# A dense part computed once for all samples and set into PSUM ahead of each tile's sums

## The chip, the cores and the metric

The kernel runs on one core of a Trainium2 chip (TensorE = PE, VectorE = DVE, ScalarE = ACT, GpSimd = POOL, SyncE = SP). The metric is the device time of one execution in microseconds, less is better; the given time is the median of three runs. All arithmetic is float32, save for one small spreading of indices in bfloat16.

## The reference

A recommendation tower: 26 embedding lookups, two "CIN" layers, and a top network over them and 16 dense inputs.

```python
e = stack([tbl_f[ids[:, f]] for f in range(26)], axis=1)          # (512, 26, 32)
def _cin_layer(x_prev, x0, W, b):
    return einsum('bik,bjk,hij->bhk', x_prev, x0, W) + b[None, :, None]
x1 = _cin_layer(e, e, W1, b1)                                     # W1 (128, 26, 26)
x2 = _cin_layer(x1, e, W2, b2)                                    # W2 (128, 128, 26)
z = sum(concatenate([x1, x2], axis=1), axis=-1)                   # (512, 256)
h = concatenate([z, dense_ctx], axis=1)                           # (512, 272)
h = maximum(h @ W_top1 + b_top1, 0)                               # (512, 512)
h = maximum(h @ W_top2 + b_top2, 0)                               # (512, 256)
y = h @ W_top3                                                    # (512, 1)
```

The last 16 rows of `W_top1` meet `dense_ctx` alone; that product is "the dense part" of h1 below.

## The kernel before, in words

**Weights first, data after.** The two CIN layers are folded into sums over symmetric pairs and triples of fields. From W1 and W2 the kernel makes a weight table: TensorE transposes W2 (`w2`, line 828, seven groups of up to four 128x128 blocks, `W2T`), ScalarE copies them to `w2T` (389), TensorE multiplies them with the pair sums `S` (843, 15 slices `SLICES`, two PSUM places `p_f` in turn), ScalarE saves each slice (`save_f`, 409 to 416) to `wsym` and to a buffer `F`, VectorE adds the parts of `F` into `wsym` (`add`, 625, and `high_pairs`, 630), and TensorE transposes `wsym` into `WT` (960; copied out by ScalarE at 454 and VectorE at 774).

**Lookups.** GpSimd gathers rows by indirect DMA (303, 88 of them). Four fields with small tables are instead looked up on TensorE: `spread_over` (805) spreads the indices, VectorE makes one-hot matrices (525, `one_hot`), `look_up` (814) multiplies them with the table, and `choose` (533, 541) picks the row out of PSUM.

**Four tiles of 128 samples.** For each tile VectorE turns the rows to columns (`eT`, 580; 586 into PSUM) in five groups of fields and forms products of pairs (606), ScalarE spreads the columns into `e_diag` (`spread`, 322 and 325). TensorE then does eight turns (`TURNS`): a turn is eight matmul instructions of the first chunk (868) and eight of the second (876). ScalarE saves the first chunk (`save_first`, 333 and 335, semaphore `t_saved[0]`), VectorE the second (`save_second`, 760 to 764, `t_saved[1]`). Three DMAs by SP rearrange a part of it into `gmix`. Then `z_sums` (888): 32 slots of weights times `T` into `p_z2` (64 instructions), three more into `p_x`; ScalarE saves `z` (343, 345); `h1_sums` (918) adds `wt1`'s part into `p_h1` and `p_z2`; ScalarE saves h1 (354); `h2_sums` (930), `y_sums` (941).

**The order on each engine is the program's own.** While TensorE does tile t's sums, VectorE and ScalarE prepare tile t+1: ScalarE's order is spread of groups 0 to 2, `save_z`, spread of group 3, `save_h1`, spread of group 4, `save_h2`. VectorE begins tile t+1 after its last `save_second` of tile t.

**The dense part** is done tile by tile. `dense_rows` is the sixth DMA in SP's queue, behind idx, W2 and four tables; after slice 0 TensorE transposes it (851) and ScalarE copies it to `denseT` (394). `dense_part(t)` (896) puts four 128x128 products (eight instructions) into the banks of h1, with `start`, which also clears `p_z2`; it stands after tile t's last turn, ahead of `z_sums(t)`. `z_sums` waits for both `t_saved` first.

Two banks are shared in the region that is touched: `p_x` holds the looked-up rows of tiles 0 and 2.

Of the kernel before, what the change touches and what calls it, by code (L numbers as in the profile page):

```python
# [4 lines left out]
P = 128  # L5
# [91 lines left out]
def program(nc, ids, tables, dense, W1, b1, W2, b2, Wt1, bt1, Wt2, bt2, Wt3, y):  # L97
# [3 lines left out]
    with ctx:  # L101
# [14 lines left out]
        FK = FW - KEPT  # L116
        region1 = sb("region1", [P, max(FIELDS * FK, STEPS * PAIRS)])
        F = region1[:, 0:FIELDS * FK].rearrange("p (j n) -> p j n", n=FK)
# [51 lines left out]

        def ps_two(name):
            return ctx.enter_context(nc.psum_tensor(name, [P, 2, 512], f32))
# [20 lines left out]
        dense_t, dense_saved = sem("dense_t"), sem("dense_saved")  # L193
        w2t_done, w2t_saved = sem("w2t_done"), sem("w2t_saved")
# [56 lines left out]
        def _(sp):  # L251
# [5 lines left out]
            sp.dma_start(dense_rows[:, :, :], dense.rearrange("(p t) d -> p t d", t=TILES)).then_inc(dense_in, 16)  # L257
# [9 lines left out]
            sp.dma_start(wt1d[:, :], Wt1[2 * P:2 * P + DENSE, :]).then_inc(top_in, 16)  # L267
# [41 lines left out]
        def _(act):  # L309
            act.dma_start(w1[:, :, :], W1).then_inc(w1_in, 16)  # L310
            act.dma_start(S[:, 0:1], b1.unsqueeze(1), allow_slow_non_contiguous=True).then_inc(b1_in, 16)
            def spread(t, g):
# [3 lines left out]
                if g == 0:  # L316
                    if t < 2:
                        act.wait_ge(static_ready[t], 2)
# [49 lines left out]


# [6 lines left out]
            nc.scalar.copy(S[:, XU:SQ].rearrange("p (u a) -> p u a", a=A), pair_sum[:, A:FIELDS, 0:A]).then_inc(s_ready, 1)  # L376

# [13 lines left out]

            def save_dense():
                act.wait_ge(dense_t, 1)
                nc.scalar.copy(denseT[0:DENSE, :, :, :],
                               p_t[0][0][0:DENSE, :].rearrange("d (t q s) -> d t s q", t=TILES, q=QUADS)
                               ).then_inc(dense_saved, 1)

            def save_f(n):
# [16 lines left out]
                c0, c1 = (KEPT if j0 < A else XU), (FW if j0 >= TOP else FW0)  # L415
                nc.scalar.copy(F[:, j0:j1, c0 - KEPT:c1 - KEPT][:, ::-1, :], banks[:, :, c0:c1]).then_inc(f_saved, 1)  # L416
# [39 lines left out]
            for t in range(1, TILES):  # L456
# [9 lines left out]
                for k in range(1, TURNS):  # L466
                    save_first(t, k)
# [333 lines left out]
        def _(pe):  # L801
# [19 lines left out]
            for t in range(TILES):  # L821
                spread_over(t)
# [179 lines left out]
```

## Time and profile before

| what | us |
|---|---|
| median of three runs | 153.18 (153.02 to 153.47) |
| the profiled execution, its own time | 154.73 |
| its span, first to last instruction | 152.7 |
| TensorE busy in the span | 137.3 (90%) |
| TensorE weight loads, beside it | 124.8 (82%) |
| VectorE busy | 106.8 (70%) |
| ScalarE busy | 88.4 (58%) |
| GpSimd busy | 88.8 (58%) |

TensorE's granted clock is full in all 40 slices. The page gives the busy time of each engine, the chain that ended last followed back from the last instruction, and groups of instructions by line. The profiled execution's time lies 2.03 us above its span, and the median of the unprofiled runs 0.5 us above that span; differences of the span are taken as differences of the time.

### The profile page before, as it was taken

Reading aid. Unit: us, or ns where it says so; the run is one execution under the profiler, and the core shown is the slowest. Engines: PE = TensorE matmul, PEld = TensorE weight load, DVE = VectorE, ACT = ScalarE, POOL = GpSimd, SP = SyncE. Lnnn points to the kernel's source line nnn. Section 1 sums busy time; section 2 is a strip of 40 time slices with the busy share of each in tenths; the row PEclk is TensorE's granted clock in tenths of the full one; section 3 lists DMA queues with packets and bytes.
Section 4 is the critical chain, followed back from the end, with each engine's and each line's share of the span. In section 5 each row is a group of like instructions: output and inputs, shape, how many; then the busy total and the mean of one; then the engine's idle time right before and its main releaser. Section 6 shows DMA issues by size and latency. Waiting matters only on the chain.

```text
span 152.7 us, 3289 instructions
## 1 busy us (share of the span) xinstructions
PE 137.3 (90%) x1169; PEld 124.8 (82%) x1169; DVE 106.8 (70%) x397; ACT 88.4 (58%) x295; POOL 88.8 (58%) x96
## 2 busy tenths in 40 slices
PE   0259999598999997999999999999999999999993
PEld 0249757244899996998899999899999999999992
DVE  5899499789999899995256799635689925560010
ACT  3067469977868885929543395944358683430031
POOL 2587777777778877777777777777777200000000
PEclk9999999999999999999999999999999999999999
DMA  5952700001123002001110121010021000001000
GB/s 128 350 185 61 160 15 15 16 13 14 16 46 119 8 13 44 13 15 16 19 13 13 17 46 13 13 17 13 13 36 25 9 0 4 0 0 34 1 0 3
DMA packets 7350, 5.86 MB, mean 38 GB/s; under 512 B 3473, under 2 KB 6805, under 8 KB 7206
## 3 DMA queue, kind: packets, MB, share of 16 engines
q1 hardware_dynamic: 4230, 3.86, 8.8%
q0 software_dynamic: 2816, 1.45, 6.5%
q10 hardware_dynamic: 288, 0.35, 0.8%
q8 instruction: 9, 0.15, 0.4%
q14 instruction: 7, 0.06, 0.1%
HBM read 5.18 MB, written 0.00 MB: 34 GB/s over the span
## 4 chain that ended last, share of the span: by engine, by line
PE 63%; DVE 17%; ACT 9%; DMA 6%; issue 3%; SPq 0%; DVEq 0%; ACTq 0%
PE p_zh L888 19%; PE p_t L868 15%; PE p_t L876 8%; DVE region L625 7%; DMA region<-in_L_rec_W 6%; PE p_x L930 5%; ACT e_diag L325 4%; PE p_zh L896 3%; PE p_t L828 2%; DVE e_diag L476 2%; DVE rows L541 2%; PE p_x L888 2%; DVE pairs L606 2%; PE p_x L941 1%; PE p_t L843 1%
## 5 line engine op out<-in xcount | busy, mean ns | idle before, releaser
L303 POOL DMA_INDIRECT rows<-in_tbl,idx x88 | 87.9, 999 | 29.9 <-issue 26.5
L888 PE MATMUL p_zh<-region 124*128 124x128 f32 x256 | 29.6, 277 | 0.0
L888 PEld LDWEIGHTS p_zh<-region 124*128 124x128 f32 x256 | 28.9, 192 | 0.5
L325 ACT COPY e_diag<-eT 32x160 f32<-32x160 f32 (+2 forms) x80 | 28.6, 358 | 0.8
L333 ACT COPY region<-p_t 124x352 f32<-124x352 f32 x32 | 14.5, 452 | 20.7 <-PE p_t L868 19.8
L760 DVE COPY L<-p_t 74x208 f32<-74x208 f32 x24 | 8.9, 371 | 22.8 <-PE p_t L876 22.8
L868 PE MATMUL p_t<-e_diag,region 128*124 128x108 f32 x128 | 17.1, 277 | 0.0
L868 PE MATMUL p_t<-e_diag,pairs 128*124 128x108 f32 x128 | 17.0, 276 | 0.0
L868 PEld LDWEIGHTS p_t<-e_diag,region 128*124 128x124 f32 x128 | 15.1, 188 | 0.5 <-issue 0.4
L868 PEld LDWEIGHTS p_t<-e_diag,pairs 128*124 128x124 f32 x128 | 15.1, 188 | 0.3 <-issue 0.2
L606 DVE TENSOR_TENSOR region<-eT,p_w 128x288 f32<-128x288 f32 (+11 forms) x42 | 12.6, 366 | 0.4
L625 DVE TENSOR_TENSOR region<-region 128x35 f32<-128x35 f32 (+24 forms) x79 | 11.6, 225 | 0.1
L843 PE MATMUL p_zh<-S,region 128*128 128x352 f32 (+1 forms) x26 | 9.4, 482 | 2.0 <-ACT region L416 2.0
L876 PE MATMUL p_t<-e_diag,pairs 128*74 128x72 f32 x128 | 11.1, 229 | 0.0
L876 PE MATMUL p_t<-e_diag,region 128*74 128x72 f32 x128 | 11.1, 229 | 0.0
L876 PEld LDWEIGHTS p_t<-e_diag,region 128*74 128x74 f32 x128 | 10.2, 147 | 0.0
L876 PEld LDWEIGHTS p_t<-e_diag,pairs 128*74 128x74 f32 x128 | 10.2, 147 | 0.0
L843 PE MATMUL p_t<-S,region 128*128 128x352 f32 (+1 forms) x26 | 9.6, 482 | 0.6 <-ACT region L416 0.6
L343 ACT ACTIVATE z<-p_zh,bias_k 128x128 f32<-128x128 f32 x4 | 1.5, 368 | 14.1 <-PE p_zh L888 14.1
L843 PEld LDWEIGHTS p_zh<-S,region 128*128 128x128 f32 x26 | 4.5, 189 | 5.6 <-issue 4.2
L580 DVE STREAM_TRANSPOSE eT<-rows 128x160 f32<-128x160 f32 (+2 forms) x20 | 8.9, 487 | 0.2
L930 PE MATMUL p_x<-region 128*128 128x128 f32 x56 | 7.8, 282 | 0.8 <-ACT region L354 0.7
(118 smaller groups left out, 219.2 us busy)
## 6 DMA issues: line engine op xcount, KB each, us to landing
region<-in_L_rec_W SPq DMA_DIRECT2D x1, 1664.0 KB, 9.3
rows<-in_tbl,idx POOLq DMA_INDIRECT x88, 2.4
wt<-in_W_top SPq DMA_DIRECT2D x1, 512.0 KB
region<-in_W_top SPq DMA_DIRECT2D x1, 512.0 KB
region<-in_tbl SPq DMA_DIRECT2D x4, 125.0 KB
w<-in_L_rec_W ACTq DMA_DIRECT2D x1, 338.0 KB, 3.8
gmix<-L SPq DMA_DIRECT2D x4, 56.0 KB
gmix<-L SPq DMA_DIRECT2D x4, 30.0 KB
```

The source lines that it names most:

```text
L303: pool.indirect_dma_start(rows[:, t, f * EMB:(f + 1) * EMB], None, tables[f], bass.IndirectOffsetOnAxis(ap=idx[:, t, f:f + 1], axis=0),).t ...
L325: last = nc.scalar.copy(e_diag[t % 2][part, :, q, slot(f0):slot(f1)], eT[part, :, f0:f1])
L333: nc.scalar.copy(T[0:ROWS0, t % 2, 0:LONG, cols].rearrange("p s (b q) -> p s b q", q=QUADS), sums[0:ROWS0, 0:LONG, :, :])
L580: nc.vector.transpose(eT[:, :, f0:f1].rearrange("p b f -> p f b"), rows[:, t, f0 * EMB:f1 * EMB].rearrange("p (f k) -> p f k", k=EMB)).the ...
L606: last = nc.vector.tensor_tensor(pairs[t % 2][:, :, r:r + a1 - a0], eT[:, :, a0:a1], own.to_broadcast([P, STEPS, a1 - a0]), ALU.mult)
L625: return nc.vector.tensor_tensor(dst, dst, src, ALU.add)
L760: nc.vector.tensor_copy(L[0:ROWS1, :, cols].rearrange("p s (b q) -> p s b q", q=QUADS), sums[0:ROWS1, A - CUT:SINGLES1, :, :])
L843: last = nc.tensor.matmul(p_f[n % 2][:, j1 - 1 - j, 0:width], w2T[:, j, :], S[:, 0:width], start=True, stop=True)
L868: last = nc.tensor.matmul(p_t[0][k % 2][0:ROWS0, b * w:(b + 1) * w].rearrange("p (q j) -> p q j", q=QUADS), pairs[t % 2][:, s, 0:ROWS0], e ...
L876: last = nc.tensor.matmul(p_t[1][k % 2][0:ROWS1, b * w:(b + 1) * w].rearrange("p (q j) -> p q j", q=QUADS), pairs[t % 2][:, s, ROWS0:PAIRS ...
L888: last = nc.tensor.matmul(out, w, x, start=(n == 0 and not cleared), stop=(n == len(terms) - 1), skip_group_check=cleared)
L930: last = nc.tensor.matmul(h2_sum(t, c), wt2[:, k, c * P:(c + 1) * P], h1[:, k, :], start=(k == 0 and (c == 0 or t == LAST)), stop=(k == TO ...
```

## The change

1. `dense_rows` and `wt1d` leave SP's queue and are issued on ScalarE's queue, as second and third DMA, between `w1` and the 512-byte load of b1 into `S`.
2. TensorE begins with the transposes of `dense_rows` (into `p_x`); ScalarE begins with the copy to `denseT`. Then TensorE computes the dense part of all 512 samples as four products of 16x128 by 16x512, with `spread_over(0)` and `(1)` ahead of the last and `(2)`, `(3)` behind it; only then come W2's transposes. ScalarE keeps the products in a new SBUF tile `seeds` (`keep_dense`, two copies ahead of the copies to `S` and two behind). `seeds[:, :, 2, :]` is zeroed by VectorE.
3. Ahead of each tile's `z_sums` the seeds are copied into `p_h1` and `p_z2`: for tile 0 by VectorE (two copies, after `choose(3)`), for later tiles by ScalarE after the save of turn 3. The matmuls add to them with `start=False`. `dense_part` is gone.
4. `z_sums` waits for `t_saved[0]` alone, runs the slots below `LONG` = 22, waits for `t_saved[1]`, and runs the rest.
5. `look_up(2)` goes to `p_z2` rather than `p_x`, and waits for `f_saved` 14 rather than for `chosen_ready`; look-ups use `start` only for the first block. The transposes of `wsym` wait for `rows_ready` 2, not 3.
6. VectorE's order at the start: `first_sums` now ahead of `split_rows`; the ones of `e_diag[0]` (`diag_ones`, 482) move behind `first_weights`, and those of `e_diag[1]` are strewn between the additions into `wsym`.
7. `F` becomes `F_low` and `F_high`, packed closer; the same elements are copied and added.

```diff
-        F = region1[:, 0:FIELDS * FK].rearrange("p (j n) -> p j n", n=FK)
+        F_low = region1[:, 0:A * LOW].rearrange("p (j n) -> p j n", n=LOW)
+        F_high = region1[:, A * LOW:A * LOW + NB * HIGH_F].rearrange("p (j n) -> p j n", n=HIGH_F)
...
+        seeds = sb("seeds", [P, TILES, 1 + TOP1 // P, P])
...
+        p_dense = [p_t[0][0], p_t[0][1], p_w, p_x]
-        p_over, p_rows = p_t[1] + [p_z2, p_h1], [p_x, p_w, p_x, p_h1]
+        p_over, p_rows = p_t[1] + [p_z2, p_h1], [p_x, p_w, p_z2, p_h1]
...
-            sp.dma_start(dense_rows[:, :, :], dense.rearrange("(p t) d -> p t d", t=TILES)).then_inc(dense_in, 16)
...
-            sp.dma_start(wt1d[:, :], Wt1[2 * P:2 * P + DENSE, :]).then_inc(top_in, 16)
...
             act.dma_start(w1[:, :, :], W1).then_inc(w1_in, 16)
+            act.dma_start(dense_rows[:, :, :], dense.rearrange("(p t) d -> p t d", t=TILES)).then_inc(dense_in, 16)
+            act.dma_start(wt1d[:, :], Wt1[2 * P:2 * P + DENSE, :]).then_inc(wt1d_in, 16)
             act.dma_start(S[:, 0:1], b1.unsqueeze(1), allow_slow_non_contiguous=True).then_inc(b1_in, 16)
...
+            act.wait_ge(dense_t, 1)
+            nc.scalar.copy(denseT[0:DENSE, :, :, :],
+                           p_x[0:DENSE, :].rearrange("d (t q s) -> d t s q", t=TILES, q=QUADS)).then_inc(dense_saved, 1)
+
+            def keep_dense(c):
+                act.wait_ge(dense_done, c + 1)
+                nc.scalar.copy(seeds[:, :, c if c < 2 else c + 1, :],
+                               p_dense[c][:, :].rearrange("p (t n) -> p t n", t=TILES)).then_inc(dense_kept, 1)
+
+            keep_dense(0)
+            keep_dense(1)
...
+            keep_dense(2)
+            keep_dense(3)
...
             for n in range(len(SLICES)):
                 save_f(n)
-                if n == 0:
-                    save_dense()
...
                     save_first(t, k)
+                    if k == 3:
+                        act.wait_ge(h1_saved, 4 * t)
+                        nc.scalar.copy(p_h1[:, 0:2 * P], seeds[:, t, 0:2, :].rearrange("p c n -> p (c n)"))
+                        nc.scalar.copy(p_z2[:, 0:3 * P], seeds[:, t, 2:5, :].rearrange("p c n -> p (c n)")
+                                       ).then_inc(seeded, 1)
...
+            nc.vector.memset(seeds[:, :, 2, :], 0.0).then_inc(seed_zero, 1)
...
             top_fields()
+            diag_ones(1, 0)
...
             pairs_static(1)
-            diag_ones(1)
             choose(2)
             choose(3)
+            dve.wait_ge(rows_ready, TILES)
+            nc.vector.tensor_copy(p_z2[:, 0:3 * P], seeds[:, 0, 2:5, :].rearrange("p c n -> p (c n)"))
+            nc.vector.tensor_copy(p_h1[:, 0:2 * P], seeds[:, 0, 0:2, :].rearrange("p c n -> p (c n)")
+                                  ).then_inc(seeded_first, 1)
...
             pe.wait_ge(ident_ready, 1)
-            pe.wait_ge(ident_b_ready, 1)
-            pe.wait_ge(over_ready, 1)
+            pe.wait_ge(dense_in, 16)
             for t in range(TILES):
-                spread_over(t)
+                last = nc.tensor.matmul(p_x[0:DENSE, t * P:(t + 1) * P], dense_rows[:, t, :], ident[:, :],
+                                        start=True, stop=True)
+            last.then_inc(dense_t, 1)
+            pe.wait_ge(dense_saved, 1)
+            pe.wait_ge(wt1d_in, 16)
+            for c in range(TOP1 // P):
+
+                nc.tensor.matmul(p_dense[c][:, :], wt1d[:, c * P:(c + 1) * P],
+                                 denseT[:, :, :, :].rearrange("d t s q -> d (t s q)"), start=True, stop=True
+                                 ).then_inc(dense_done, 1)
+                if c == 2:
+                    pe.wait_ge(ident_b_ready, 1)
+                    pe.wait_ge(over_ready, 1)
+                    spread_over(0)
+                    spread_over(1)
+            spread_over(2)
+            spread_over(3)
             pe.wait_ge(w2_in, 16)
             for i, (j0, j1) in enumerate(W2T):
                 if i >= 4:
                     pe.wait_ge(w2t_saved, i - 3)
+                else:
+                    pe.wait_ge(dense_kept, i + 1)
...
             def z_sums(t):
-                for chunk in (0, 1):
-                    pe.wait_ge(t_saved[chunk], TURNS * (t + 1))
+                pe.wait_ge(t_saved[0], TURNS * (t + 1))
                 if t:
                     pe.wait_ge(y_saved, t)
                     pe.wait_ge(z_saved, 2 * t)
+                    pe.wait_ge(seeded, t)
+                else:
+                    pe.wait_ge(seeded_first, 1)
+
+                for s in range(SLOTS):
+                    if s == LONG:
+                        pe.wait_ge(t_saved[1], TURNS * (t + 1))
+                    if s != Z1_ONE:
+                        last = nc.tensor.matmul(p_z2[:, 0:P], WT[0:ROWS0, s, :], T[0:ROWS0, t % 2, s, :],
+                                                start=False, stop=(s == SLOTS - 1), skip_group_check=True)
+                last.then_inc(z2_done, 1)
...
-            dense_part(0)
...
-                    dense_part(t + 1)
```

## Rows read from the trace of the kernel before

**Rows 1.** The chain that ended last, in time: start us, us, what.

```profile
1.22 9.26 DMA region<-in_L_rec_W
15.55 1.79 PE p_x L814 x16
17.34 0.70 PE p_t L843 x2
18.04 0.98 PE p_t L851 x8
30.89 0.70 issue
```

**Rows 2.** DMA issues: KB each, us from issue to landing.

```profile
S<-in_L_rec_b ACTq DMA_DIRECT2D x1, 0.5 KB, 7.0
w<-in_L_rec_W ACTq DMA_DIRECT2D x1, 338.0 KB, 3.8
dense_rows<-in_dense_ctx SPq DMA_DIRECT2D x1, 32.0 KB, 9.3
```

**Rows 3.** DMA queues from 4.5 to 8 us: packets, MB, share of 16 engines.

```profile
q1 hardware_dynamic: 102, 1.36, 91.8%
q10 hardware_dynamic: 41, 0.00, 0.7%
```

**Rows 4.** Timeline, start of the kernel: start us, us, engine, line, shapes, idle before.

```profile
1.16 0.45 ACTq L311 DMA_DIRECT2D S<-in_L_rec_b  x1
6.79 1.08 PE L805 MATMUL p_t<-ident_b,over 128*125 128x128 bf16 x8 [6.79 <-DVE over L511]
7.67 1.06 PE L805 MATMUL p_zh<-ident_b,over 128*125 128x128 bf16 x8
17.47 0.69 DVE L533 TENSOR_TENSOR chosen<-p_x,which 128x512 f32<-128x512 f32 x1 [2.03 <-PE p_x L814]
19.05 0.57 ACT L394 COPY denseT<-p_t 16x512 f32<-16x512 f32 x1 [0.32 <-PE p_t L851]
29.84 1.05 DVE L630 TENSOR_TENSOR region<-region 128x126 f32<-128x126 f32 x3 [0.93 <-ACT region L416]
```

**Rows 5.** Timeline from the weight table's end to tile 0's sums.

```profile
51.97 0.88 DVE L482 MEMSET e_diag<- 32x64 f32 x4
57.54 0.68 DVE L774 COPY region<-p_w 124x512 f32<-124x512 f32 x1
58.14 0.67 DVE L774 COPY region<-p_t 124x512 f32<-124x512 f32 x1
58.27 0.65 PE L960 MATMUL p_w<-ident,region 128*124 128x128 f32 x4 [1.04 <-DVE region L774]
60.16 0.48 ACT L454 COPY region<-p_t 124x384 f32<-124x384 f32 x1 [0.18 <-PE p_t L960]
```

**Rows 6.** The chain again, around the start of two z_sums.

```profile
61.20 7.34 PE p_zh L888 x64
...
85.58 1.08 PE p_zh L896 x8
86.67 7.34 PE p_zh L888 x64
```

**Rows 7.** Timeline, tile 1's last turns, its sums, and tile 2's preparation.

```profile
82.24 0.45 ACT L333 COPY region<-p_t 124x352 f32<-124x352 f32 x1 [0.86 <-PE p_t L868]
...
85.44 0.22 ACT L335 COPY region<-p_t 64x80 f32<-64x80 f32 x1
86.17 0.33 DVE L764 COPY region<-p_t 64x176 f32<-64x176 f32 x1
...
93.90 0.47 DVE L580 STREAM_TRANSPOSE eT<-rows 128x160 f32<-128x160 f32 x1
94.98 1.40 ACT L325 COPY e_diag<-eT 32x160 f32<-32x160 f32 x4
96.41 1.14 ACT L354 ACTIVATE region<-p_zh,bias 128x128 f32<-128x128 f32 x4
```

More of the change, by code:

```diff
@@ L476, in diag_zeros, with diag_ones @@
                 nc.vector.memset(e_diag[n][:, :, :, :], 0.0).then_inc(diag_zero[n], 1)
-            def diag_ones(n):
+            def diag_ones(n, q):
                 dve.wait_ge(diag_zero[n], 1)
-                for q in range(QUADS):
-                    last = nc.vector.memset(e_diag[n][q * EMB:(q + 1) * EMB, :, q, 0:COLS:COLS - 1], 1.0)
-                last.then_inc(static_ready[n], 1)
+                nc.vector.memset(e_diag[n][q * EMB:(q + 1) * EMB, :, q, 0:COLS:COLS - 1], 1.0).then_inc(static_ready[n], 1)
             def pairs_static(n):
@@ L571, in _ @@
             first_weights()
+            for q in range(QUADS):
+                diag_ones(0, q)
             dve.wait_ge(which_ready, 1)
@@ L738, in _ @@
             own_high_rows(CUT, A)
+            diag_ones(1, 1)
             middle_second()
+            diag_ones(1, 2)
             low_pairs_first(4, CUT)
@@ L742, in _ @@
             dve.wait_ge(low_first, 1)
+            diag_ones(1, 3)
             low_pairs_second()
@@ L845, in _ @@
                 last.then_inc(f_done, 1)
-                if n == 0:
-                    pe.wait_ge(dense_in, 16)
-                    pe.wait_ge(w2t_saved, 5)
-                    for t in range(TILES):
-                        last = nc.tensor.matmul(p_t[0][0][0:DENSE, t * P:(t + 1) * P], dense_rows[:, t, :], ident[:, :],
-                                                start=True, stop=True)
-                    last.then_inc(dense_t, 1)
                 if n == 4:
@@ L884, in first_turn, with weighted @@
                 turn(t, 0)
-            def weighted(out, terms, cleared=False):
+            def weighted(out, terms):
                 for n, (w, x) in enumerate(terms):
-                    last = nc.tensor.matmul(out, w, x, start=(n == 0 and not cleared), stop=(n == len(terms) - 1),
-                                            skip_group_check=cleared)
-                return last
-            def dense_part(t):
-                if t:
-                    pe.wait_ge(h1_saved, 4 * t)
-                for c in range(TOP1 // P):
-                    nc.tensor.matmul(h1_sum(c), wt1d[:, c * P:(c + 1) * P],
-                                     denseT[:, t, :, :].rearrange("d s q -> d (s q)"),
-                                     start=(c % 2 == 0), stop=False, skip_group_check=True)
+                    last = nc.tensor.matmul(out, w, x, start=(n == 0), stop=(n == len(terms) - 1))
+                return last
             def z_sums(t):
-                for chunk in (0, 1):
-                    pe.wait_ge(t_saved[chunk], TURNS * (t + 1))
+                pe.wait_ge(t_saved[0], TURNS * (t + 1))
                 if t:
```

47 lines of the change are left out of this document (22 added, 25 removed).

## The prediction, made before the changed kernel was run

> **What bounds the kernel now.** I read the chain in order of time first, then the timeline around each place that the diff touches, then the DMA views. The chain has three parts. From the start to 10.5 us it is W2's DMA (1.22 + 9.26 = 10.48), and TensorE's transposes of W2 start 0.05 later; from there TensorE is busy through `look_up(0)`, which ends at 17.34, and goes on with slice 0, the transposes of the dense rows and slice 1 [rows 1]. The reader is to see that VectorE hangs on this: `choose(0)` started at 17.47, after 2.03 us of idleness that TensorE ended [rows 4]. From there VectorE has 0.93 us of idleness, ended by ScalarE's save of a slice [rows 4], and 0.70 us that no view explains [rows 1]; after that it runs without a gap to the copies of `WT` at 57.54, and TensorE waits for these [rows 5]. So in this part a late start of W2's transposes is passed on nearly whole, and VectorE's own work is on the path. From 61.2 us TensorE sets the time, except between `z` and `h2`, where ScalarE's spread of group 3 and its save of h1 stand in the chain's way [rows 7].
>
> **The dense part taken off each tile.** `dense_part` cost 1.08 us on the path ahead of `z_sums` [rows 6]. It also covered the wait for `t_saved[1]`, which came at 86.17 + 0.33 = 86.50 [rows 7]; that is why the split wait matters. Now the first 21 slots need only ScalarE's save, done at 85.44 + 0.22 = 85.66 [rows 7]. z2 can start at about 85.70 instead of 86.67 [rows 6], 0.97 earlier; I take 0.1 off for a TensorE that starts after a short idle time, so 0.87. The slots behind `LONG` come 21/32 of 7.34 = 4.8 us later, long after `t_saved[1]`. The three `gmix` transfers are issued where they were and their consumer had never waited; it comes 0.9 us earlier, which I take as still covered (bound: all of the 0.87 lost on the last tile).
>
> For tiles 1 and 2 the 0.87 does not arrive whole. ScalarE's spread of group 3 began at 94.98, right behind the save of z; it needs VectorE's transpose, done at 93.90 + 0.47 = 94.37 [rows 7]. VectorE is not moved forward, since it begins after the last `save_second`. The spread can begin at 94.41, 0.57 earlier, and the save of h1 behind it (96.41) moves by as much [rows 7]. The other tile's rows give 0.61. So the three tiles give 0.57 + 0.61 + 0.87 = 2.05 us; bounds 1.4 and 2.7 (the last without a hold anywhere and no restart cost).
>
> **ScalarE's seed copies** sit after turn 3's save. Each turn leaves ScalarE 0.86 us idle [rows 7]. VectorE's copies of 512 columns followed one another in 0.60 [rows 5] and ScalarE's copy of 384 columns took 0.48 [rows 5], so 384 + 256 columns take some 0.8. They fit, and PSUM has two places for the turns: nothing. If that cover were gone: 0.8 a tile.
>
> **Tile 0.** VectorE's two seed copies come after `choose(3)`, on its path to 57.54: 640 columns at 0.60 per 512 is 0.75, with a start and the wait for its own last reduction 0.9 (bounds 0.65 and 1.1). In exchange `dense_part(0)` goes: z2 started at 61.20 [rows 6], and the last copy of `WT` ended at 60.16 + 0.48 = 60.64 [rows 5], so 0.45 comes back. Spreading out the four `diag_ones(1)`, which took 0.88 together [rows 5] though each writes only 64 columns, saves something between 0 and 0.5; I take 0.2. Tile 0 together: 0.9 - 0.45 - 0.2 = +0.25.
>
> **The start.** Here lies the question. TensorE now begins with work that needs `dense_rows`, and every transpose of W2 stands behind it. Work to be done between the landing and W2's transposes:
> - transposes of the dense rows, 0.98 [rows 1], with a start about 1.05;
> - ScalarE's copy, 0.57 [rows 4], with two hand-overs 0.65;
> - four products of 512 columns. Two instructions of 415 columns took 0.70 [rows 1], so two of 512 take 0.86, four products 3.45;
> - four `spread_over`. Eight of their instructions follow in 7.67 - 6.79 = 0.88 [rows 4], so 1.77; they were done before W2 arrived and are now in the same row.
>
> Sum 6.9 us. To be hidden it must start at 3.6, before `w1` itself lands (0.74 + 3.8 = 4.5) [rows 2].
>
> When does `dense_rows` land? It takes the place in ScalarE's queue that b1's load had, issued at 1.16 [rows 4], with as many rows, 128. That one landed 7.0 us after issue, at 8.16 [rows 2]. The reason is in [rows 3]: q10 is ScalarE's queue, and from 4.5 to 8 us its 41 last small packets trickle through between the 102 large ones of q1, which is W2 (91.8% of the engines' time; 13 KB each). The dense packets are larger (256 bytes against 4) but as many. I take 8.2. `wt1d`, a few packets behind, is needed only 1.7 us later. Then W2's transposes start at 8.2 + 6.9 = 15.1 instead of 10.5: D = 4.6 us late. ScalarE's two `keep_dense`, the 18 copies to `S`, two more and the copies to `wsym` run beside TensorE and end before the first group of W2 must be saved; the one-hots and `s_ready_dve` come later too but before slice 0.
>
> What of D arrives: VectorE's path takes up 0.93, leaving 3.7; the path by the slices gets back the 0.98 of the dense transposes, which no longer stand between slices 0 and 1 [rows 1], leaving 3.65. So +3.7 at 29.84 [rows 4]. If the unexplained 0.70 also gives way, 3.0.
>
> The Trainium skill (DMA: Bandwidth & Descriptors, section Queues, rings and completion order) says that a DMA engine takes turns between queues by whole packets of some 9 to 17 descriptors. By that a queue's nine small entries per engine would go in one turn, and the dense rows would be in soon after `w1`: that is the early rival below. In [rows 3] b1's packets go singly instead, which speaks against it.
>
> **The other moves.** `look_up(2)` waited for a free bank and now waits for the 14th saved slice, which comes at the same place; the transposes of `wsym` wait for fewer rows; `F` has the same copies; the zeroing of the seeds and VectorE's new order lie in the time in which it would wait for `look_up(0)`. Nothing for all of these; the cover is VectorE's 2.03 us of idleness [rows 4], which grows by D.
>
> **Sum.** +3.7 + 0.25 - 2.05 = +1.9. The profiled span of 152.7 becomes 154.6 (its own time 154.73 becomes 156.6), and the median 153.18 becomes 155.1. Less than 0.3% either way (0.46 us) is about what a measurement of this kernel cannot tell from no change.
>
> **Rivals.**
> - *The dense rows land early*, with `w1`, at 4.6. Then W2's transposes start at 11.6, D = 1.1, of which 0.2 is left after VectorE's slack: 0.2 + 0.25 - 2.05 = -1.6, 151.6 us. For it: `w1` took 3.8 and of the 144 small packets that b1's load would make (one a row, one more for each engine) all but 41 had gone by 4.5 [rows 3]. Against it: the seven-microsecond landing of the row that stood in the same place, and a DMA is complete only with its last packet. The tiles' gain decides as soon as D is under about 2.9, that is a landing before 6.4. Chance 0.20.
> - *In between*, a landing from 5.5 to 7.3: D of 1.9 to 3.9, the time from 152.3 to 154.3. Chance 0.13; most of it within or above no change.
> - *`wt1d` becomes the wait.* It stands behind the dense rows, and the dense rows themselves took 9.3 us when they stood behind others in SP's queue [rows 2]. If it lands at 11 rather than before 9.9, D grows by 1.1: 156.2. Chance 0.10.
> - *Seed copies delay the turns*, 0.3 to 0.8 a tile on top of the forecast: 156 to 157.5. Against it the 0.86 of idleness. Chance 0.05.
> - *The forecast*, landing at 8 to 8.5: 0.52. Its own range is 154.1 (the 0.70 gives way, the ones save 0.5) to 156.0 (seed copies 1.1, the tiles give only 1.6).
>
> Range 152.0 to 156.3: it leaves out most of the early rival and the slow end of the last. Faster: the early rival and a small part of the one between, 0.24. Same 0.06. Slower 0.70.
>
> **What the profile after would show.** TensorE's first transposes of W2 near 15.1 us, not 10.5, with the dense transposes near 8.2 ended by a wait for the DMA, and `dense_rows` at about 7.0 us to landing. `choose(0)` near 22.1. The first z2 near 65.2. In the tiles, `z_sums` 0.1 us behind ScalarE's last save; from tile 0's z2 to tile 1's 24.5 us instead of 25.47 (86.67 - 61.20), and 24.9 to the next; after the last tile's turns nothing in between. The prediction is wrong if `dense_rows` lands before 6.4, if the 3.7 is absorbed between 17 and 57 us by something that I count as tight, or if the seeds' copies or the split wait cost TensorE more than they free.

## The result, and the profile after

The changed kernel took 164.27 us (median of 10 runs, 161.46 to 165.30) against 153.29 us for the kernel before in the same comparison (10 runs, 153.02 to 154.13). The ratio is 1.0623, 95% interval 1.0581 to 1.0664; it takes only the faster executions of each kernel, as do the ratios in the table below, and so lies under the 1.072 that the two medians give. The forecast was 155.1 us, 152.0 to 156.3: the direction was right and the size outside the range, +11.0 us for a forecast of +1.9. The profiled execution took 160.24 us, with a span of 158.4 (before: 154.73 and 152.7). Its mean granted TensorE clock was 0.998; of the twelve executions of this kernel on that chip two had 0.998 or 0.999 and spans of 158.4 and 159.6, four had 0.989 and 161.1 to 161.7, and six had 0.979 and 162.2 to 163.5. That spread is part of the answer.

The chain in order of time, start of the kernel (start us, us, what); it answers to [rows 1]:

```profile
1.16 6.38 DMA dense_rows<-in_dense_ctx
...
7.67 1.88 PE p_x L851 x8
...
9.58 0.58 ACT denseT L377
...
10.21 3.78 PE p_t L858 x4
13.98 1.71 PE p_w L858 x2
15.69 1.04 PE p_t L833 x8
16.73 2.00 PE p_x L858 x2
18.73 1.05 PE p_zh L833 x8
19.78 1.71 PE p_t L875 x8
```

The chain no longer begins with W2's DMA but with `dense_rows`, and TensorE stands in it without a break from 10.21 on: two products took 3.78 us, the third 1.71, the fourth 2.00, with the spreads between them. W2's first transposes start 0.2 earlier on the timeline than in the chain, at 19.57, instead of 15.1 (forecast) and 10.53 (before).

The timeline of TensorE around those transposes (start us, us, engine, line, shapes, idle before), and VectorE behind them:

```profile
19.57 1.92 PE L875 MATMUL p_t<-ident,region 128*128 128x128 f32 x8
21.28 0.68 PE L875 MATMUL p_w<-ident,region 128*128 128x128 f32 x4
...
22.25 1.09 PE L875 MATMUL p_t<-ident,region 128*128 128x128 f32 x8
...
23.41 1.95 PE L843 MATMUL p_x<-region 125*128 125x128 f32 x16
```

```profile
25.49 0.69 DVE L548 TENSOR_TENSOR chosen<-p_x,which 128x512 f32<-128x512 f32 x1 [0.90 <-PE p_x L843]
38.66 3.04 DVE L497 MEMSET e_diag<- 128x3584 f32 x1 [0.70 <-issue]
63.91 0.56 DVE L777 COPY p_zh<-seeds 128x384 f32<-128x384 f32 x1
64.38 0.42 DVE L778 COPY p_zh<-seeds 128x256 f32<-128x256 f32 x1
65.63 0.67 DVE L802 COPY region<-p_w 124x512 f32<-124x512 f32 x1
```

Eight transposes of 128 columns take 1.09 at 22.25, once the clock is up, and eight took 1.92 at 19.57. `choose(0)` comes at 25.49, 8.02 later than the 17.47 of [rows 4]. The large memset (before at 31.59) is 7.07 later, so VectorE absorbed 0.95. The seeds' two copies then take 0.9 (63.91 to 64.80), and the first copy of `WT` is at 65.63, 8.09 later than in [rows 5].

TensorE where tile 0's sums begin (answers to [rows 5, 6]), and then the starts of z2 for tiles 1 and 2:

```profile
66.36 0.65 PE L997 MATMUL p_w<-ident,region 128*124 128x128 f32 x4 [2.28 <-DVE region L802]
...
69.01 7.16 PE L944 MATMUL p_zh<-region 124*128 124x128 f32 x62 [0.79 <-ACT region L470]
...
93.54 7.41 PE L944 MATMUL p_zh<-region 124*128 124x128 f32 x64
...
118.39 7.41 PE L944 MATMUL p_zh<-region 124*128 124x128 f32 x64
```

z2 of tile 0 is 7.81 later than before (61.20, [rows 6]; in the timeline, where the end of the dense part overlaps it, 61.13). Tile 0 to tile 1 takes 24.53 and the next 24.85, where 24.5 and 24.9 were forecast. The last z2, at 143.25, is 5.66 later than before (137.59), and 158.4 - 152.7 = 5.7. The sum of this one execution is then: start and VectorE up to the memset +7.07, seeds and the rest of tile 0's table +1.02, the dense part of tile 0 gone -0.28, the three tiles -2.15.

TensorE's wait for VectorE ahead of the last `WT` transposes has grown from 1.04 [rows 5] to 2.28.

ScalarE at tile 1's last turns (answers to [rows 7]):

```profile
87.22 0.45 ACT L340 COPY region<-p_t 124x352 f32<-124x352 f32 x1 [0.86 <-PE p_t L908]
...
87.68 0.38 ACT L486 COPY p_zh<-seeds 128x256 f32<-128x256 f32 x1
87.99 0.48 ACT L487 COPY p_zh<-seeds 128x384 f32<-128x384 f32 x1
88.64 0.45 ACT L340 COPY region<-p_t 124x352 f32<-124x352 f32 x1 [0.18 <-PE p_t L908]
```

The two seed copies fall into the idle 0.86, of which 0.18 is left, and the turns keep their distance of 1.42.

### The profile page after: what moved, and what is told of

Read it like the earlier page. It is cut to its first block, busy times and chain, and to the rows that moved or that the text cites. A ratio compares the mean times of both kernels' runs of the same rounds, so it can differ in the third digit from the quotient of the medians.

```text
span 158.4 us, 3255 instructions
## 1 busy us (share of the span) xinstructions
PE 140.2 (89%) x1145; PEld 122.7 (77%) x1145; DVE 108.4 (68%) x400; ACT 92.3 (58%) x305; POOL 89.5 (57%) x96
## 4 chain that ended last, share of the span: by engine, by line
PE 51%; DVE 33%; ACT 5%; issue 5%; DMA 4%; ACTq 0%; DVEq 0%
PE p_t L908 14%; PE p_zh L944 9%; DVE pairs L627 8%; PE p_t L916 8%; DVE region L646 7%; PE p_x L968 5%; DMA dense_rows<-in_dense_ctx 4%; DVE eT L601 3%; DVE region L627 3%; DVE rows L556 3%; ACT e_diag L332 2%; PE p_t L858 2%; DVE e_diag L497 2%; DVE chosen L548 2%; PE p_t L875 2%
## 5 line engine op out<-in xcount | busy, mean ns | idle before, releaser
L908 PEld LDWEIGHTS p_t<-e_diag,region 128*124 128x124 f32 x128 | 15.1, 188 | 0.5 <-issue 0.4
L908 PEld LDWEIGHTS p_t<-e_diag,pairs 128*124 128x124 f32 x128 | 15.1, 188 | 0.3 <-issue 0.2
L851 PE MATMUL p_x<-ident,dense_rows 128*16 128x128 f32 x8 | 1.9, 411 | 7.7 <-DMA dense_rows<-in_dense_ctx 7.7
```

Of the source, the lines that this page charges most:

```text
L908: last = nc.tensor.matmul(p_t[0][k % 2][0:ROWS0, b * w:(b + 1) * w].rearrange("p (q j) -> p q j", q=QUADS), pairs[t % 2][:, s, 0:ROWS0], e ...
```

## The experiments

Thirteen runs on several chips, each beside the kernel before on the same chip. "First z2" is the start (us) of tile 0's z2 in the timeline of the profiled execution, which is one execution and can be a long one: 61.13 in the kernel before and 69.01 in the changed kernel. Diffs are against the changed kernel unless said.

| kernel | median us | before, same chip | ratio (95%) | first z2 |
|---|---|---|---|---|
| e1_same | 164.62 | 153.30 | 1.0747 (1.0674 to 1.0820) | 70.75 |
| e2_warm | 160.26 | 153.30 | none: 4 runs, 156.64 to 162.80 | 67.29 |
| e3_first | 159.99 | 153.30 | 1.0467 (1.0392 to 1.0541) | 67.40 |
| e4_no_dense | 152.81 | 153.30 | 0.9921 (0.9874 to 0.9968) | 60.71 |
| e5_fill | 161.98 | 153.34 | 1.0583 (1.0542 to 1.0625) | 68.82 |
| e6_before | 155.95 | 153.34 | none: 2 runs, 153.25 and 158.65 | 60.76 |
| e7_before_warm | 153.48 | 153.34 | 0.9996 (0.9966 to 1.0025) | 59.80 |
| e8_no_dense_fill | 151.53 | 153.34 | 0.9877 (0.9855 to 0.9900) | 60.21 |
| e9_moved | 153.30 | 154.33 | 0.9947 (0.9901 to 0.9992) | 61.08 |
| e10_no_split | 155.82 | 154.33 | 1.0108 (1.0062 to 1.0155) | 62.43 |
| e11_first_fill | 155.74 | 154.33 | 1.0126 (1.0078 to 1.0173) | 65.62 |
| e12_hot | 161.74 | 155.46 | 1.0413 (1.0370 to 1.0455) | 70.28 |
| e13_moved2 | 154.80 | 155.46 | 0.9872 (0.9815 to 0.9930) | 60.41 |

The theory after the first profile: the dense part runs at TensorE's lower clock and pushes W2's transposes back by some 10 us. Its rival: the rise comes from the tiles' side (seeds, packed `F`, split wait), or from the landing of the dense rows.

**e1_same**, the changed kernel unaltered.

> The changed kernel itself, unaltered, beside the runs of the kernel before on the same chip. What is on the table: its profiled execution had a span of 158.4 us, but its other runs took 161 to 165 us, and the longer they are, the lower their mean granted clock (0.998 at a span of 158.4, 0.989 at 161.1 to 161.7, 0.979 at 162.2 to 163.5). Theory C (TensorE's clock): TensorE stands still until the dense rows land and then runs the whole dense part at the lower of its two levels, and how long it stays there differs from run to run; runs spread over 158 to 164 us of span again, and the first transposes of W2 start near 19.8 us wherever the record falls. Rival R (the operations themselves): products of 16 rows by 512 columns take 1.7 us each whatever the clock; then the times would not spread and the clock would have nothing to do with it.

Its profiled execution is one of the longer kind, span 162.1. Windows of 2 us (window, us, then busy us and count of PE, PEld, DVE, ACT, POOL, granted clock, DMA share, GB/s):

```profile
66.00:68.00 2.00, 0.74 (x7) 0.74 (x8) 1.84 (x5) 0.00 (x0) 1.61 (x2) 1.00 0.23 47
68.00:70.00 2.00, 2.00 (x11) 1.62 (x9) 1.22 (x2) 0.59 (x1) 1.48 (x2) 0.51 0.14 14
...
```

```profile
67.26 0.65 PE L997 MATMUL p_w<-ident,region 128*124 128x128 f32 x4 [2.23 <-DVE region L802]
...
70.75 9.34 PE L944 MATMUL p_zh<-region 124*128 124x128 f32 x64 [0.72 <-ACT region L470]
```

The second fence is TensorE's timeline. The granted clock goes to 0.5, which is 1.2 GHz of 2.4, less than a microsecond behind the idle 2.23, and z2 takes 9.34 instead of 7.38 to 7.41. More of W2's transposes ran at the lower level too (21.13 and 21.98: 1.06 each for four, where the first profile has 0.68 and 0.62), and `look_up(0)` started at 24.36, 0.95 later than in the first profile. The account closes: z2 starts 1.74 later and lasts 1.96 longer, 3.70 together, and 162.1 - 158.4 = 3.7. So there are two losses, one at the start and one in the middle.

**e2_warm**: TensorE is given work until the dense rows land.

```diff
             pe.wait_ge(ident_ready, 1)
+            for _ in range(18):
+                nc.tensor.matmul(p_h1[:, 0:P], ident[:, :], ident[:, :], start=True, stop=True)
             pe.wait_ge(dense_in, 16)
```

> The changed kernel with 18 products of the identity with itself (128 x 128, float32) put ahead of TensorE's wait for the dense rows, into a bank that nothing uses yet; the result is the same. They fill about the time from 1.5 to 7.5 us. Theory C: the transposes of the dense rows then take 1.0 us for eight instructions (1.88 in the changed kernel), the four products 0.86 us each (1.7), W2's transposes start near 14.8 us instead of 19.8, the span is 153 to 154.5 us, and the spread between runs is gone. Rival R: the products stay at 1.7 us and the span at 158 or more.

```profile
8.26 1.05 PE L853 MATMUL p_x<-ident,dense_rows 128*16 128x128 f32 x8
9.97 1.98 PE L860 MATMUL p_t<-denseT,wt1d 16*128 16x512 f32 x4 [0.66 <-ACT denseT L377]
11.79 1.02 PE L860 MATMUL p_w<-denseT,wt1d 16*128 16x512 f32 x2
...
13.34 1.78 PE L860 MATMUL p_x<-denseT,wt1d 16*128 16x512 f32 x2
...
15.97 1.92 PE L877 MATMUL p_t<-ident,region 128*128 128x128 f32 x8
```

The same instructions, in TensorE's timeline: transposes 1.05 instead of 1.88, two products 1.98 instead of 3.78. W2's transposes come 3.6 earlier, at 15.97. So it was the clock, and not the shape, that doubled these instructions. But the fourth product takes 1.78 again and the transposes of W2 1.92: the level fell inside the dense part (the windows record 1.00 until 12 us and 0.50 from 14 to 20). The middle loss stayed (z2 took 9.48). So the kernel was not repaired: a span of 153 to 154.5 without spread was expected, and the four were 154.8 to 161.0.

**e3_first**: `dense_rows` and `wt1d` issued ahead of `w1`.

```diff
-            act.dma_start(w1[:, :, :], W1).then_inc(w1_in, 16)
             act.dma_start(dense_rows[:, :, :], ...).then_inc(dense_in, 16)
             act.dma_start(wt1d[:, :], ...).then_inc(wt1d_in, 16)
+            act.dma_start(w1[:, :, :], W1).then_inc(w1_in, 16)
```

> The changed kernel with the loads of the dense rows and of the dense part's weights issued ahead of w1 on ScalarE's queue. Landing theory: the rows land near 4.5 us (idx, first in SP's queue, took 3.7 us) instead of 7.5, and all of TensorE's start moves forward by 3: W2's transposes start near 16.8, span 155.4 us, still at the lower clock; w1 comes a few tenths later, which costs nothing. Rival: small packets beside W2 land near 7.5 wherever they stand; span 158.4.

`dense_rows` landed 2.0 after issue instead of 6.4, but `w1` took 8.0 instead of 3.5, and in VectorE's order the sums of `w1` stand ahead of `split_rows`, which makes the indices (`over`) that the spreads need: TensorE waited 1.51 for them, until 12.35. The products still took 3.78 for two, and W2's transposes started at 16.28. The landing 4.8 earlier bought 3.3. The middle loss was here too, only shorter: behind an idle 2.30 four transposes took 1.11 instead of 0.65, and the record is back at 1.00 before z2, which took 7.38. The mean clock of this execution was 0.989, against 0.979 in e1_same.

**e4_no_dense**: the dense part is left out. ScalarE writes zeros into the seeds once; the products, their transposes and copies are gone; everything on the tiles' side stays.

```diff
-            for c in range(TOP1 // P):
-                nc.tensor.matmul(p_dense[c][:, :], wt1d[:, c * P:(c + 1) * P], ...)
+            nc.scalar.activation(seeds..., ident..., ACT.Copy, scale=0.0).then_inc(dense_kept, 1)
```

> The dense part is left out altogether: no transposes of the dense rows, no products; ScalarE writes zeros into all seeds in its idle time near 3 us. Everything else of the change stays (seed copies, split wait, strewn ones), so this shows what the tiles gain when the start costs nothing. By the prediction's terms: -2.05 us for three tiles, +0.25 at tile 0 (in the profile of the changed kernel it rather looks like +0.8): span 150.9 to 151.5, against 152.7 of the kernel before. Rival: the seeds and the split wait gain less than that once the start doesn't lag, since VectorE, not TensorE, bounds the tiles; then 152 or more.

Spans of 149.5 to 149.8 at a clock of 1.0, and 151.0 to 152.4 at 0.989 or 0.978. The tiles' side thus makes the kernel faster, and the whole loss of the start belongs to the dense part. The middle loss is here without it: z2 of 9.67, begun at a clock of 0.50, behind an idle 2.38. So it belongs to the tiles' side.

**e5_fill**: TensorE is given products inside that idle time.

```diff
             for i in range(WT_BANKS):
+                if i == 5:
+                    pe.wait_ge(t_saved[0], TURNS)
+                    for _ in range(8):
+                        nc.tensor.matmul(p_t[0][1][:, 0:P], ident[:, :], ident[:, :], start=True, stop=True)
```

> The changed kernel with eight products of the identity with itself put into TensorE's wait for VectorE's copies of WT (2.2 to 2.3 us long in all runs so far, 1.04 in the kernel before), into a bank that is free there; the result is the same. Theory M (a second loss of clock in the middle): in the runs with a mean clock of 0.979 the granted clock is 0.5 for about seven us around the first tile's z sums (64 matmuls take 9.3 us instead of 7.4), since TensorE stood still before; with the wait filled the clock stays at 1 there, every run's span is 157.5 to 158.8 us, and the spread between runs is gone. Rival: the low clock there comes from something else (the chip, the data), and the runs spread over 158 to 164 us as before.

```profile
63.74 1.95 PE L997 MATMUL p_t<-ident 128*128 128x128 f32 x16
66.20 0.65 PE L1001 MATMUL p_w<-ident,region 128*124 128x128 f32 x4 [0.52 <-DVE region L802]
```

In TensorE's timeline the idle 2.28 is now 0.52, and the mean clock was 0.998 to 1.0 in all four executions, with spans of 158.3 to 161.0. The middle loss is gone in every run. What is left, 7 to 10 us above the kernel before's usual 151.3, must lie elsewhere. The 7 of the profiled execution (158.3) are the start; the three others had 159.8 to 161.0 at a recorded clock of 1.0, where 157.5 to 158.8 was expected, and have no trace, so what lengthened them is not shown.

**e6_before**, the kernel before again, and **e7_before_warm**, with products ahead of its own start (12 ahead of the spreads, 2 behind them).

> The kernel before, unaltered, for a second profile. In the runs beside the first experiments its span was 151.2 to 151.4 us, 1.4 less than in the profiled execution of the prediction, 152.7. Expected: W2 lands 1.4 us earlier than the 10.48 us of that execution, as it does in all traces of the changed kernel (7.3 to 7.7 us after issue instead of 9.3), and everything behind it moves with it. Rival: W2 lands where it did, and the difference is elsewhere.

> The kernel before with 12 products of the identity with itself ahead of TensorE's first work and two behind the spreading of the indices, while it waits for W2. Theory C: W2's transposes then run at the higher clock from the first on (26 in 3.0 us instead of 5.0), and the span falls by 1 to 1.5 us, to about 150; VectorE's 0.9 us of slack takes nothing from this since it starts earlier too. Rival: the gathers or VectorE bound the start as soon as TensorE is faster; then 151 still.

TensorE's timeline of e6 first, then that of e7:

```profile
9.39 1.98 PE L828 MATMUL p_t<-ident,region 128*128 128x128 f32 x8 [0.58 <-DMA region<-in_L_rec_W]
...
14.04 1.95 PE L814 MATMUL p_x<-region 125*128 125x128 f32 x16
```

```profile
9.30 1.19 PE L832 MATMUL p_t<-ident,region 128*128 128x128 f32 x8 [0.73 <-DMA region<-in_L_rec_W]
...
13.63 2.02 PE L814 MATMUL p_x<-region 125*128 125x128 f32 x16 [0.28 <-ACT region L389]
```

The kernel before also ran its first eight transposes at the lower level, 1.98 against 1.19. With the higher level TensorE waits for ScalarE's saves instead, `look_up(0)` comes only 0.41 earlier, and the time doesn't change: the fall of 1 to 1.5 us that was expected is a miss. VectorE then waits 0.63 for a gather, until 25.75, so TensorE's lead doesn't reach the tiles. The other use of the two runs: W2 landed 8.1 and 8.0 after issue, where the profile that I forecast from had 9.26. That profile was 1.4 us longer (span 152.7) than the usual 151.3 of that kernel, and its large memset (31.59) came 1.33 later than in e7 (30.26). The changed kernel doesn't wait for W2, so that delay is counted against it in the medians and not in the two profiles. e6's own profile is of the long one of its two executions, in which gathers came late: VectorE waited 1.86 for one until 27.09 and 3.13 for another until 115.79, ahead of the last tile; so of W2's earlier landing only 0.40 is left at its memset (31.19). The other execution took 153.25.

**e8_no_dense_fill**: e4 with e5's products. It leaves the dense part out as e4 does.

> As the run without the dense part (left out, seeds are zero), with the filling of TensorE's wait in the middle. That run had spans of 149.5 to 149.8 us at a clock of 1.0, 151.0 to 151.4 at 0.989 and 152.4 at 0.978. Theory M: all runs lie at 149.4 to 149.9, that is 1.5 to 1.9 under the kernel before, which is what the prediction's terms for the tiles give (-2.05 + 0.25). Rival: the spread stays.

151.53 us, ratio 0.9877. Three of its executions had spans of 149.6 to 149.8 at a clock of 1.0; the fourth, without a trace, had 152.9 at 0.989, so the filling did not end every fall. The tiles' side alone is worth 1.8 us of gain.

**e9_moved**: the dense part has to be computed somewhere. The kernel before, with the tiles' side of the change; the products for tiles 1 to 3 stand behind slices 6, 10 and 12 and in TensorE's idle time in the middle, and tile 0 keeps its own `dense_part`.

```diff
+                if n in (6, 10, 12):
+                    product((6, 10, 12).index(n))
...
             for i in range(WT_BANKS):
+                if i == 5:
+                    product(3)
```

> The kernel before with the tile side of the change and none of its start. The dense rows stay in SP's queue and are transposed after slice 0 as before; tile 0 keeps its own dense part; for tiles 1 to 3 the four products (16 x 128 by 16 x 384) are made where TensorE waits anyway: behind slices 6, 10 and 12, and in the wait for VectorE's copies of WT. ScalarE keeps them between its slice saves, copies the seeds into PSUM after turn 3, and z_sums waits for the second chunk only from slot 22 on. The packed F is taken over, since without it the seeds don't fit. Theory (the tile side gains what the prediction said, the start loses it): -2.05 us against the kernel before, a span near 149.3 where that one has 151.3, clock 1.0 in nearly all runs, since TensorE's wait in the middle is no longer than before. Rival: the products and ScalarE's four more copies fall on the path of the slices, which costs 1 to 2 us; then 150.5 to 151.5.

```profile
61.08 7.41 PE L950 MATMUL p_zh<-region 124*128 124x128 f32 x64
...
85.64 7.41 PE L950 MATMUL p_zh<-region 124*128 124x128 f32 x64
...
110.51 7.41 PE L950 MATMUL p_zh<-region 124*128 124x128 f32 x64
```

In TensorE's timeline from one z2 to the next are 24.56 and 24.87. From VectorE's large memset (30.33) to the first z2 are 30.75, against 61.13 - 31.59 = 29.54 in the kernel before (29.57 in e6, 29.54 in e7): the products among the slices and in the middle cost 1.21, and the tiles give 2.09. A span near 149.3 was expected; the six were 150.8 to 153.4, so the rival, that the products fall in part on the path, came true. The ratio is 0.5% below 1, and its interval all but touches 1.

**e10_no_split**: e9, but `z_sums` waits for both engines' saves as the kernel before did.

> The same, but z_sums of tiles 1 to 3 waits for both chunks before its first slot. The prediction took it that the dense part also covered the wait for the second chunk: its save ends 0.84 us after the first's, so z2 starts at most 0.13 us earlier than before and the tiles gain nearly nothing: span 150.9 to 151.3. Rival: the removed 1.08 us of matmuls count by themselves and the split adds little; then 149.3 to 149.8, as in the run beside it.

```profile
62.50 7.34 PE p_zh L949 x64
87.90 7.38 PE p_zh L949 x64
```

That is the chain in order of time: 25.4 from one z2 to the next, as before the change (25.47). The dense part is off the tiles, and nothing is gained: TensorE stands idle for 1.02 ahead of each z2 instead. The three tiles take 76.3 from the first z2 to the last, against 74.3 in e9, so the 2 us need the split wait. That the split alone, with the dense part left in its place, would gain nothing was argued from [rows 6] and [rows 7] and has no run. The kernel even came out 1% slower than before (spans 153.2 to 154.4, expected 150.9 to 151.3): it keeps the 1.2 us that the products cost, and in the profiled execution W2's transposes began late (9.81) and ran slowly, so that `look_up(0)` started at 15.42, 1.40 later than in e9.

**e11_first_fill**: all the repairs that leave the dense part in front: e3's order, VectorE's `split_rows` ahead of `first_sums` again, e5's products.

> The changed kernel with the dense rows and weights first in ScalarE's queue (they landed at 2.8 us that way), VectorE's split_rows again ahead of first_sums so that the index spreading isn't late, and the middle wait filled. Theory C: at the lower clock the dense part takes 1.9 + 0.65 + 4 x 1.71 + 2.1 = 11.5 us wherever it starts, so W2's transposes start at 14.3, still 5 us after W2 has landed (8.9): span 153 to 154.5 with a clock of 1.0. Rival: with the landing out of the way the dense part hides behind W2, W2's transposes start before 10, span 149.5.

```profile
5.26 3.78 PE L858 MATMUL p_t<-denseT,wt1d 16*128 16x512 f32 x4 [0.66 <-ACT denseT L377]
...
14.63 1.92 PE L875 MATMUL p_t<-ident,region 128*128 128x128 f32 x8
...
19.91 1.95 PE L843 MATMUL p_x<-region 125*128 125x128 f32 x16
```

The timeline of TensorE: W2's transposes at 14.63, `look_up(0)` 5.9 later than e6's 14.04, the clock at the lower level until then, and 155.74 us. Even with the earliest landing the dense part in front loses, since it is 9.4 us long at this level (5.26 to 14.63) and W2 had landed by 8.9 (7.7 after its issue).

**e12_hot**: e2 and e5, with two products of the identity behind each dense product, to hold the clock.

> The changed kernel with the 18 identity products ahead of the dense rows, two more behind each of the four dense products, and the middle wait filled; the result is the same. In the run with the 18 alone the granted clock fell to 0.5 again at 13 us, in the middle of the dense part, and W2's transposes ran at the lower level. Theory C: with products of 128 rows between, the clock holds; then the start is what the prediction priced at the higher level: dense products 0.86 us each, W2's transposes from about 16 us on and within 3.5 us, look_up(0) from 19.6 instead of 23.2 to 24.4, span 153.5 to 155 us against 158.3 to 161.0 with the middle wait filled alone. The work added is 1.8 us of that. Rival: the clock has little to do with it and the start stays as long; 158 or more.

```profile
8.00:12.00 4.00, 3.34 (x14) 1.44 (x12) 0.05 (x1) 1.16 (x2) 3.09 (x4) 1.00 0.50 118
12.00:14.00 2.00, 2.00 (x6) 1.23 (x6) 0.00 (x0) 1.83 (x16) 1.42 (x2) 0.58 0.24 74
...
18.00:22.00 4.00, 4.00 (x20) 2.97 (x19) 2.72 (x5) 1.19 (x5) 3.09 (x4) 0.50 0.39 119
22.00:24.00 2.00, 2.00 (x17) 2.00 (x16) 2.00 (x12) 1.80 (x4) 1.40 (x2) 0.86 0.08 12
```

A miss. The windows show the clock at 1.00 to about 12.3 us, then at 0.50 to 22 us, with TensorE busy from 9.32 on (0.66 idle ahead of that). The added products made the stretch longer and didn't hold the clock; W2's transposes came at 20.90 instead of about 16. So no run has the whole dense part at the higher level, and that the kernel would then have met the forecast is not shown.

**e13_moved2**: e9 with two products among the slices and two in the middle.

```diff
-                if n in (6, 10, 12):
-                    product((6, 10, 12).index(n))
+                if n in (6, 10):
+                    product((6, 10).index(n))
...
                 if i == 5:
+                    product(2)
                     product(3)
```

> As the kernel with the moved dense part, with two of its products behind slices 6 and 10 and two in the wait for VectorE's copies of WT, kept by ScalarE there. In that run ScalarE's three copies between the slices put tile 0's first turn at 43.67 us, some 1.4 later than it would be without, and tile 0's z2 at 61.08; the middle wait of 1.04 us is only partly used. Theory (ScalarE's copies among the slices are what it lost): one copy less there, 0.5 us earlier at the first turn, but 0.6 us more of TensorE's work in the middle; span 150.0 to 150.6, against 150.8 of that run. Rival: the middle is as full; 150.8 to 151.4.

```profile
56.06 1.55 PE L849 MATMUL p_t<-denseT,wt1d 16*128 16x384 f32 x4
...
60.41 7.41 PE L951 MATMUL p_zh<-region 124*128 124x128 f32 x64
```

154.80 us on a chip on which the kernel before took 155.46 and both spread more than elsewhere: spans of 150.5 to 155.2, expected 150.0 to 150.6. The ratio, 0.9872, rests on few executions; it is below 1 clear of its interval, while a lead over e9 (0.9947, another chip) is not shown. From VectorE's large memset (30.39) to the first z2 are 30.02, so the cost of 1.21 is down to 0.48. The profiled execution was the longest, since its last tile's z2 came 29.86 behind the one before it instead of 24.85: VectorE waited 2.06 for a gather, until 113.74, and TensorE stood idle for 2.77 until 122.59 and went on at a clock of 0.50 (124 to 128).

## Why the prediction was wrong, step by step

**The landing was about right.** `dense_rows` took 6.38 to land, forecast 7.0, and the transposes began at 7.67, not 8.2. The early rival (a landing before 6.4 us from the start of the kernel) did not happen, nor the one in between, whose own bounds were added up a little off (a landing at 7.3 makes D 3.7, not 3.9); `wt1d` was no wait. e3 shows that it could have been had by the order of the queue, at the price of `w1`. The row of the load that had stood in the same place was the right one to read.

**The work between landing and W2's transposes was mis-sized: this is the step that failed.** I summed it to 6.9; it took 19.57 - 7.67 = 11.9. The transposes with ScalarE's copy took 2.54 instead of 1.70, and the four products with the spreads 9.36 instead of 5.22. The products were priced from `L843` at 17.34 and the transposes from `L851` at 18.04 [rows 1], rows from a stretch in which TensorE had been working for seven microseconds. At the lower level the four products took 7.41 (3.57, 1.84 and 2.00, start to start) instead of 3.45; the spreads took 1.95 instead of 1.77. The new place has it standing still until 7.67. e2 has the same instructions at the higher level: 1.82 from the first two products to the third (9.97 to 11.79), priced 1.73, and 1.05 for the transposes, priced 1.05. So the prices were right for that level, to some 10%, and wrong for the place. What could have warned me was in TensorE's timeline of the kernel before:

```profile
10.53 1.97 PE L828 MATMUL p_t<-ident,region 128*128 128x128 f32 x8 [1.79 <-DMA region<-in_L_rec_W]
...
14.00 1.32 PE L828 MATMUL p_t<-ident,region 128*128 128x128 f32 x8
```

The first eight of W2's transposes took 1.97 and a later eight of the same shape 1.32: the level rose in between. I read 10.53 to 15.39 as W2's transposes and didn't divide it.

The granted clock's record is no help in this stretch. It shows 1.00 in the changed kernel's windows while the durations are doubled, and eight transposes that took 1.92 (19.57) have the same 1.00 beside them as eight that took 1.09 (22.25). The same holds of the "full in all 40 slices" that I wrote of the kernel before.

```profile
18.00:20.00 2.00, 2.00 (x12) 1.34 (x11) 1.68 (x3) 1.19 (x4) 1.62 (x2) 1.00 0.90 265
...
22.00:24.00 2.00, 2.00 (x20) 2.00 (x19) 1.85 (x23) 2.00 (x6) 1.39 (x3) 1.00 0.09 11
```

The Trainium skill (TensorE: Matmul & The Clock Gate, Part 1) says that the default state is the throttled one, that activity releases it, and that clock records on trn2 have been seen to be unreliable. The doubled durations behind 7.67 us without work agree with the first, the 1.00 beside them with the last.

**What of D arrives.** D was 19.57 - 10.53 = 9.04 at the first transpose, forecast 4.6. The transposes themselves came out 1.02 shorter in this execution, so 8.02 reached `choose(0)`, and VectorE took up 0.95 of it by 38.66, forecast 0.93. The absorption was right; that W2's transposes would be shorter in the later place was not foreseen.

**Tile 0.** The seeds cost 0.9 and a little more, as forecast. Spreading the `diag_ones` saved nothing (forecast 0.2): each still takes 0.11, and the last of them (54.93) has 0.16 of idle time ahead of it. `dense_part(0)` gave 0.28 instead of 0.45. Together +0.74 instead of +0.25.

**Not foreseen: the seeds' copies lengthen TensorE's idle time.** The sum has them only on VectorE's path. TensorE, which waits at the end of that path, stood still for 2.28 instead of 1.04, and in ten of twelve executions the mean clock tells of a fall somewhere. The profiles of e1_same, e2, e3 and e4 have it at this idle time. In e1_same it cost 1.96 in z2 and 1.74 - 0.95 = 0.79 ahead of it, 2.75 together. e5 and e8 show that the idle time is the cause, by putting products there: the fall is gone in seven of their eight executions. That the seeds' copies are what lengthened it is read from VectorE's rows and was not tested by itself.

**The tiles** gave 2.15 for a forecast of 2.05, and e10 shows that nothing of it comes without the split wait, as argued. The copies of the seeds on ScalarE cost nothing, as forecast. Spread 3 held back part of the 0.87 as forecast: z2 to z2 24.53 and 24.85, forecast 24.5 and 24.9.

**The sum again with the measured terms.** Start +7.07, tile 0 +0.74, tiles -2.15: +5.7 in the two profiled executions. The median is +11.0: 1.4 more because the profile of before was a long one, in which W2 landed late, and about 4 because most executions of the changed kernel have spans of 161.1 to 163.5 and not 158.4; in e1_same these are the 2.75 of the middle and the 0.95 of W2's transposes. For the other executions this split is not shown; e5's leave up to 2.7 us of spread without a recorded fall.

**What stays open.** Why the clock stays low through the dense part and when it rises. By the durations it rose near 21 us in the first profile, 24 in e1_same and 18.5 in e3, each time after TensorE had gone over to W2's transposes of 128 rows, and in e12 it fell at 12.3 while TensorE worked on, with products of 128 rows between those of 16. No run separates what TensorE did before from how long it had done it. Open too is why gathers come late in some executions (e6, e13).

## What to carry to other kernels

Price an instruction from rows in which the engine did before it what it will do before it in the new place; when TensorE's work moves to where it has been idle, take the durations at the lower clock level, here twice as long for the float32 products and transposes. When work is added to another engine's path at whose end TensorE waits, ask how long that wait becomes, for a longer one can cost more than itself: 1.2 us more of it cost another 2.75 here. When a change has two halves, price them apart: here moving the dense part gained nothing on the tiles without the split wait, and the dense part was cheapest in small pieces where TensorE was already at work.

## What the runs showed of the hardware

- TensorE's two levels on f32 products of 16 rows by 512 columns: two took 3.78 us at the start of the kernel and 1.98 with other products ahead of them. Eight transposes of 128 columns: 1.86 to 1.98, and 1.05 to 1.19.
- An idle 2.23 or 2.38 us of TensorE was followed by 0.50 for some 7 us (e1_same, e4), an idle 2.30 by half of that (e3); in the first profile no fall followed an idle 2.28. With 0.52 left of it (e5) the mean clock stayed at 0.998 to 1.00 in all executions.
- The record of the granted clock read 1.00 from the start of the kernel while float32 products and transposes took twice their later time (7.67 to about 21 us in the changed kernel).
- The granted clock fell to 0.50 at about 12.3 us in e12, with TensorE busy since 9.32, and stayed there to 22 us.
- The first transfer in ScalarE's queue landed 2.0 us after issue (32 KB in 128 rows), the same transfer in second place 6.4, and the 338 KB of `w1` 3.5 in first place and 8.0 in third, beside W2 in the other queue.
